# Three-hop graph network: hop 0's scores one step later, partial sums and first-half sums spread, half of the dense part beside hop 0's first half

**Profiler page.** How to read it: one execution, slowest core, us unless ns; L and a number is a source line. 1 busy time by engine, 2 the same in 40 slices (tenths; PEclk the granted TensorE clock), 3 DMA queues, 4 the chain that set the end, 5 groups by cost and what they waited for, 6 DMA issues and landing times. The chain is left out here.

```text
span 2318.0 us, 23791 instructions
## 1 busy us (share of the span) xinstructions
PE 1118.9 (48%) x5076; PEld 910.3 (39%) x5076; DVE 1377.4 (59%) x6337; ACT 804.8 (35%) x2503; POOL 1436.9 (62%) x1415
## 2 busy tenths in 40 slices
PE   0000255555855455844026598664304669766530
PEld 0000144334744344833014386563203448556420
DVE  8888644444144654287666527548756652965980
ACT  0000144442244544066334316236534322512430
POOL 1000677774435657677767756777777775774776
PEclk9999966565565766555557869656558777865555
DMA  9200333332112333144467636224448653843661
GB/s 372 78 0 0 114 102 108 108 98 74 55 64 81 105 102 109 42 157 170 159 208 230 194 96 187 83 91 165 168 147 267 211 155 111 263 134 101 228 214 35
DMA packets 152747, 312.05 MB, mean 135 GB/s; under 512 B 35456, under 2 KB 40990, under 8 KB 152476
## 3 DMA queue, kind: packets, MB, share of 16 engines
q1 hardware_dynamic: 100604, 202.11, 25.8%
q0 software_dynamic: 44800, 82.81, 12.3%
q10 hardware_dynamic: 7200, 25.60, 2.8%
HBM read 175.45 MB, written 143.35 MB: 138 GB/s over the span
## 5 line engine op out<-in xcount | busy, mean ns | idle before, releaser
L481 POOL DMA_INDIRECT tr<-ntab_d,tidx x400 | 404.0, 1010 | 170.4 <-issue 119.3
L514 POOL DMA_INDIRECT ntab_d<-rt,lidx x400 | 418.7, 1047 | 143.8 <-issue 122.6
L481 POOL DMA_INDIRECT tr<-in_x_dram,tidx x200 | 194.4, 972 | 407.6 <-DVEq L686 236.3
L1207 PE MATMUL ps<-rt,wr 128*128 128x128 f32 x1200 | 262.1, 395 | 242.2 <-DVE wr L843 208.5
L1033 ACT ACTIVATE sqj<-ps,invc 128x128 bf16<-128x128 f32 x600 | 213.1, 374 | 364.3 <-PE ps L1207 362.5
L1207 PEld LDWEIGHTS ps<-rt,wr 128*128 128x128 f32 x1200 | 234.4, 294 | 267.0 <-DVE wr L843 228.5
L1146 PE MATMUL ps<-ident,rt 128*128 128x128 f32 x600 | 131.6, 359 | 341.2 <-DVE rt L895 307.7
L514 POOL DMA_INDIRECT out_dram<-rt,lidx x200 | 211.9, 1059 | 88.1 <-issue 60.6
L843 DVE TENSOR_SCALAR wr<-segbc,lcol,wcol 128x128 f32<-128x128 uint8 x600 | 170.2, 366 | 122.3 <-PE ps L1207 122.3
L481 POOL DMA_INDIRECT xr<-in_x_dram,hidx x200 | 202.1, 1011 | 62.3 <-issue 61.7
L1153 PE MATMUL ps<-rtT,kw 128*128 128x512 f32 x300 | 227.8, 852 | 21.1 <-ACT thT L1005 18.7
(11 more groups left out here) (226 smaller groups left out, 2146.8 us busy)
## 6 DMA issues: line engine op xcount, KB each, us to landing
agg_d<-rt SPq DMA_DIRECT2D x100, 256.0 KB
relr<-rel_d SPq DMA_DIRECT2D x100, 256.0 KB, 3.6
xr<-agg_d SPq DMA_DIRECT2D x100, 256.0 KB, 2.8
hr<-in_x_dram SPq DMA_DIRECT2D x49, 512.0 KB, 3.7
out_dram<-hr SPq DMA_DIRECT2D x49, 512.0 KB
ntab_d<-thT ACTq DMA_DIRECT2D x50, 500.0 KB, 6.1
rel_d<-relr SPq DMA_DIRECT2D x50, 256.0 KB, 2.2
acc_d<-xr SPq DMA_DIRECT2D x50, 256.0 KB, 2.7
```

The source lines that it names most:

```text
L481: G.indirect_dma_start(out=buf[:, (g % TS) * GT + t, :], out_offset=None, in_=table[:, :], in_offset=bass.IndirectOffsetOnAxis(ap=idx[:, g ...
L514: G.indirect_dma_start(out=(out if h == HOPS - 1 else ntab_d)[:, :], out_offset=bass.IndirectOffsetOnAxis(ap=lidx[:, g * GT + t:g * GT + t ...
L1207: ins = T.matmul(ps[B_T + j % 2][:, t, :], wr[:, (j % 2) * GT + t, :], rt[:, j * GT + t, :], start=True, stop=True)
```

**Old kernel.**

- median of 3 runs: 2319.81 us (2319.1 to 2327.13)
- profiled execution: 2320.21 us
- its span in the trace: 2318.0 us
- PE / PE weight load busy: 1118.9 / 910.3 us
- DVE busy: 1377.4 us (59%)
- ACT busy: 804.8 us (35%)
- POOL busy: 1436.9 us (62%)
- indirect DMA instructions on POOL: 1400

**Task.**

```python
h = relu(layernorm(x))                       # x: 50000 x 128, f32
# 25000 edges (src, dst, etype); head = src, tail = dst, rel = edge_emb[etype]
agg, out = h, 0
for _ in range(3):
    t = agg[tail]
    left, right = agg[head] @ q_w, tanh(rel * t @ k_w)
    att = sum(left * right, axis=1)
    w = segment_softmax(att, head)           # over the edges of one head node
    agg = segment_sum(w * rel * t, head) / max(count, 1)
    agg = agg / max(norm(agg), 1e-12)
    out = out + agg + h
return x + out
```

**Patch.** In hop 0 the scores of a unit are computed two steps after its gather instead of one (one step more than before), and the relation products are placed between the turns of two groups. The first half's parts go 34 tiles a step in hop 0 (before 50) and 10 in hops 1 and 2 (before 20); in hops 1 and 2 one group of sums goes into every second step instead of every step. Five groups of first-half sums then stand ahead of the second softmax; the second half's parts are cut into pieces, one ahead of each of the remaining first-half sums. Sums are scaled 6 groups behind instead of 5. The dense part's first 26,624 rows are done in 13 chunks of 2048 rows, one in each of the first 13 steps of hop 0, in the still unused second half of `rt`; the other 23 chunks of 1024 rows stand beside the sums of hops 0 and 1 and the edges of hop 1, none behind a hop and none in hop 2.

```diff
 RS = 4
 GH = NG // 2
 NB = 5
+LAG = NB + 1
+DE = 16
+NDE = 13
+XE = 3
+EROWS = P * DE
 SC = 256
 LOGN = 15
 DC = 8
 DROWS = P * DC
-ND = -(-N // DROWS)
+ZC = 1000
+NZ = N * D // (P * ZC)
+ND = -(-(N - NDE * EROWS) // DROWS)
...
 UNITS = [[g for g in (h + 2 * k, h + 2 * k + 1) if g < h + GH] for h in (0, GH) for k in range((GH + 1) // 2)]
 NU = len(UNITS)
-STEPS = [NU + 1, NG + 3, NG + 3]
-SOFT_AT = [NU // 2, GH + 2, GH + 2]
-CARRY_AT = [SOFT_AT[0] + 2, SOFT_AT[1] + 7, SOFT_AT[2] + 7]
+STEPS = [NU + 2, NG + 3, NG + 3]
+SOFT_AT = [NU // 2 + 1, GH + 2, GH + 2]
+PARTS = [34, 10, 10]
+CARRY_AT = [SOFT_AT[h] + (h > 0) + -(-Q // PARTS[h]) + 1 for h in range(HOPS)]
 def parts_at(h, s):
     n = s - SOFT_AT[h] - (h > 0)
-    each = Q // 2 if h == 0 else Q // 5
-    return range(n * each, (n + 1) * each) if 0 <= n < Q // each else range(0)
+    return range(max(n * PARTS[h], 0), max(min((n + 1) * PARTS[h], Q), 0))
 def sums_at(h, s):
     n = s - CARRY_AT[h]
-    first, each = (0, 2) if h == 0 else (1, 1)
-    n -= first
-    if n < 0 or s >= STEPS[h] - (h == 0):
+    if n < 0 or s >= STEPS[h] - 1:
         return range(0)
-    return range(min(n * each, GH), min((n + 1) * each, GH))
+    if h == 0:
+        return range(min(2 * n, GH), min(2 * n + 2, GH))
+    return range(n // 2, n // 2 + 1) if n % 2 == 1 else range(0)
+def sums_first(h):
+    return sum(len(sums_at(h, s)) for s in range(STEPS[h]))
+def sums_before(h):
+    return range(sums_first(h), min(sums_first(h) + 5, GH))
 def sums_left(h):
-    return range(sum(len(sums_at(h, s)) for s in range(STEPS[h])), GH)
-ZC = 1000
-NZ = N * D // (P * ZC)
+    return range(sums_before(h).stop, GH)
+def parts_left(h, j):
+    left = sums_left(h)
+    each = -(-Q // len(left))
+    n = j - left.start
+    return range(n * each, min((n + 1) * each, Q))
...
+        xe = [rt[:, Q + w * DE:Q + (w + 1) * DE, :] for w in range(XE)]
+        he = rt[:, Q + XE * DE:Q + (XE + 1) * DE, :]
...
         dense_at = {}
-        dense_behind = {}
         chunks = iter(range(ND))
-        for h in range(HOPS):
-            if h > 0:
-                for k in range(8 if h == 1 else 9):
-                    dense_at["edges", h, 3 * k] = next(chunks)
-            if h < HOPS - 1:
-                for k in range(8):
-                    dense_at["sums", h, GH + 3 * k] = next(chunks)
-                dense_behind[h] = [next(chunks) for k in range(8)]
+        for k in range(8):
+            dense_at["sums", 0, GH + 3 * k] = next(chunks)
+        for k in range(7):
+            dense_at["edges", 1, 3 * k] = next(chunks)
+        for k in range(8):
+            dense_at["sums", 1, GH + 3 * k] = next(chunks)
         assert next(chunks, None) is None
         def dense_rows(a, c):
-            r0 = min(c * DROWS, N - DROWS)
+            r0 = min(NDE * EROWS + c * DROWS, N - DROWS)
             return a[r0:r0 + DROWS, :].rearrange("(p j) f -> p j f", p=P)
+        def early_rows(a, c):
+            return a[c * EROWS:(c + 1) * EROWS, :].rearrange("(p j) f -> p j f", p=P)
...
+            def load_early(c):
+                if c < NDE:
+                    if c >= XE:
+                        sp.wait_ge(s_oe[c % XE], 16 * (c // XE))
+                    sp.dma_start(xe[c % XE], early_rows(x, c)).then_inc(s_xe[c % XE], 16)
+            def store_early(c):
+                sp.wait_ge(s_de, c + 1)
+                sp.dma_start(early_rows(out, c), xe[c % XE]).then_inc(s_oe[c % XE], 16)
+            load_early(0)
...
             def sums(h, j):
                 if h == HOPS - 1:
-                    if j >= 3:
-                        load_last(j - 3)
+                    if j >= LAG - 2:
+                        load_last(j - LAG + 2)
                 else:
-                    if j >= NB:
-                        store_agg(h, j - NB)
+                    if j >= LAG:
+                        store_agg(h, j - LAG)
                     dense("sums", h, j, 1)
...
             def sums(h, j):
                 weights(h, j)
-                if j >= NB:
-                    if j % NB == 0:
-                        norms(h, j // NB - 1)
-                    scale(h, j - NB)
+                if j >= LAG:
+                    if (j - LAG) % NB == 0:
+                        norms(h, (j - LAG) // NB)
+                    scale(h, j - LAG)
                 dense("sums", h, j, 1)
+            def early_out(c):
+                dve.wait_ge(s_he, c + 1)
+                V.scalar_tensor_tensor(flat2(xe[c % XE]), flat2(he), 3.0, flat2(xe[c % XE]), ALU.mult, ALU.add).then_inc(s_de, 1)
...
                     if h == 0:
-                        between = []
-                        unit, old = UNITS[s] if s < NU else [], UNITS[s - 1] if s > 0 else []
+                        unit = UNITS[s] if s < NU else []
+                        old = UNITS[s - 1] if 0 < s <= NU else []
+                        older = UNITS[s - 2] if s > 1 else []
                         for i, g in enumerate(unit):
                             dve.wait_ge(s_t[g % TS], t_value(0, g))
                             for t in range(GT):
                                 j = (g % TS) * GT + t
                                 ch.note(V.bn_stats(stats[:, i * GT + t, :], tr[:, j, :]))
                                 ch.note(V.bn_stats(stats[:, (2 + i) * GT + t, :], xr[:, j, :]))
+                        if s < NDE:
+                            dve.wait_ge(s_xe[s % XE], 16 * (s // XE + 1))
+                            for t in range(DE):
+                                ch.note(V.bn_stats(stats[:, 4 * GT + t, :], xe[s % XE][:, t, :]))
                         ch.join()
+                        between = []
+                        for g in older:
+                            between += scores(0, g)
                         if old:
-                            dve.wait_ge(s_lh, s)
+                            between += [lambda: dve.wait_ge(s_lh, s)]
                         between += [lambda g=g: product(0, g) for g in old]
                         between += [lambda g=g: types_hot(g) for g in unit]
                         between += [lambda g=g: base_rows(g) for g in old]
-                        for g in old:
-                            between += scores(0, g)
+                        if 0 < s <= NDE:
+                            between += [lambda: early_out(s - 1)]
                         if unit:
-                            layer_norm(stats, lns, 4 * GT, s_ln, between)
+                            layer_norm(stats, lns[s % 2], 4 * GT + (DE if s < NDE else 0), s_ln, between)
                         else:
                             for work in between:
                                 work()
                         carries(h, 0)
                     for j in sums_at(h, s):
                         sums(h, j)
+                for j in sums_before(h):
+                    sums(h, j)
                 softmax(h, 1)
                 for j in sums_left(h):
                     sums(h, j)
                 carries(h, 1)
                 for j in range(GH, NG):
                     sums(h, j)
+                scale(h, NG - LAG)
                 norms(h, NG // NB - 1)
                 for j in range(NG - NB, NG):
                     scale(h, j)
                     ch(V.tensor_copy(ucol[:, :], col(1)))
                     to_pe()
                     ch(V.tensor_copy(qwT[:, D:D + 1], col(2)))
-                    old = None
-                    for c in dense_behind[h]:
-                        dense_in(c, [lambda c=old: dense_out(c)] if old is not None else [])
-                        old = c
-                    dense_out(old)
...
+            def related(g):
+                act.wait_ge(s_rel, g + 1)
+                if g >= RS:
+                    act.wait_ge(s_rs[g % RS], 16 * (g // RS))
+                    act.wait_ge(s_rt, g - RS + 1)
+                A.copy(ring(relr, g, RS), ps[B_REL][:, :, :]).then_inc(s_rele, 1)
...
                     if h == 0:
-                        if s > 0:
-                            for g in UNITS[s - 1]:
-                                turned(0, g)
-                            for g in UNITS[s - 1]:
-                                tanh(0, g)
-                        if s < NU:
+                        unit = UNITS[s] if s < NU else []
+                        old = UNITS[s - 1] if 0 < s <= NU else []
+                        for g in old:
+                            turned(0, g)
+                        for i in range(2):
+                            if i < len(old):
+                                tanh(0, old[i])
+                            if i < len(unit):
+                                related(unit[i])
+                        if unit:
                             act.wait_ge(s_ln, s + 1)
                             if s >= 2:
                                 act.wait_ge(s_att, UNITS[s - 2][-1] + 1)
-                            for i, g in enumerate(UNITS[s]):
```

(94 more changed lines are left out.)

**Outcome.** Change in run time: +0.31%.

The changed kernel took 2332.69 us (median of 40 runs, 2314.47 to 2346.29) against 2324.55 us for the kernel before (40 runs); the ratio is 1.0031, 95% interval 1.0018 to 1.0044. The forecast was 2215 us.

The account below looks back on a forecast made before the run. POOL's issue of indirect transfers was taken as the bound, so the change pays only by filling holes in it; 80 - 15 + 5 + 28 + 10 - 10, about 100 us, gave 2215 us, from 2150 to 2275.

Parts of the forecast that it names:

- The cost of the early dense part: Hop 0's first half: 16 activations and 16 statistics added a step, ACT still fitting; 1 us a step, 13 to 15 us lost.
- the scores a step later: Hop 0's second half: with 34 products a step, it should give back some 80 us of 108 us idle.
- Hop 0's second half: POOL's largest hole, 550 to 900 us, 108 us idle; later scores and 34 products a step give back some 80 us.
- The tail of hop 0: Second-half products, 42.8 us in one piece, now go between sums; in hop 0 about 10 us come back.
- A gain of 28 us in hop 2 less 10 in both: Hop 2 gets 25 to 30 us back from products between sums; fewer ready sums in hops 1 and 2 lose 10.
- The 5 us forecast for dense chunks that no longer stand behind a hop: Dense chunks no longer behind the hops save about 5 us.
- The strongest counter-case named beforehand: Hop 0: ACT chain loses 68 us, second half gives 20 back; DVE eats hop 2's gain; 2350 us; slower 0.07.

**Why the prediction was wrong.**

The forecast was 2215 us, some 105 us below the kernel before (its terms add up to 98); the changed kernel took 2332.69 us, 0.3% more than before (interval 0.2 to 0.4%). The main cause: hop 0's first half, which was bound by POOL's gathers alone, became bound by a circle through the ring of gathered rows, and grew from 263 to 329 us. With the early dense part left out and the scores put back behind the base rows, the same 200 gathers took 260 us and the kernel 2237.72 us (a kernel that leaves 26,624 rows of the dense part out). Of the 102 us between the forecast sum and the two profiled executions, 51 are this stage, 23 hop 0's second half and 30 its scatters; hops 1 and 2 together came 2 us better than forecast.

- **The cost of the early dense part was read from ACT's busy time (16 activations a step that "still fit", 1 us a step, 13 to 15 us in all), and its 16 statistics on DVE were named but priced at nothing. This is the step that failed; with the place of the scores the stage lost 66 us, over 5 us a step.** Leaving the early part out gave 52 to 62 us back in the first half, and 64 us of the whole kernel. ACT did have room: it was busy 173 of the 329 us. The question to ask was what POOL waits for: the slot of five groups back, which is free only after DVE's base rows are stored. DVE's part, from the landing of the gathers to the end of the base rows, went from 6.4 to 11.8 us, because 16 statistics (3.2 us) and eight scores (2.6 us, measured with the scores put back behind the base rows) now came first. The turn was 9.7 us of gathers, 2.5 landing, 11.8 DVE and 2.7 store, some 27 us, over the 20 us that POOL needs. With one statistic instead of 16, and all ACT work kept, the 200 gathers took 299 us; without the early part at all, 277 us.
- **The forecast took "the scores a step later" as a gain alone.** In the change they also moved ahead of the product and the base rows on DVE. In the first half that order costs 17 us without the early part (277 to 260) and at least 7 with it (329 to 322), where the gathers then ran into the early chunk's multiply-add; in the second half it costs 12 to 17 us (309 to 297 with the early part, 307 to 290.5 without). Putting it back in the complete kernel gave 2301.19 us, 0.8% faster than the kernel before.
- **Hop 0's second half: 80 us were expected back, 57 came (366 to 309 us).** The mechanism was right in part. Partial sums of 34 tiles a step instead of 50 are 14 us of it. 12 to 17 us of what is missing is the order named above. The rest of the gain was not taken apart, and some of it is work moved and not saved: four groups of first-half sums went from this stage into the next.
- **The tail of hop 0: 10 us were expected back, 20 were lost (288 to 309 us).** The forecast had counted the partial sums as spread between sums, but only two groups of sums were left there, so the 100 tiles stayed in two lumps of 50, 45 us of PE in which POOL ran dry for 26.9 us. With seven groups to share them the stage still took 305 us: the lump alone is not the cause of the 20 us. The partial sums began 80 us after the last gather instead of 65, behind five groups of first-half sums where the kernel before had none; that this is the cause is likely and not shown.
- **Hops 1 and 2 came out about as forecast in sum, by luck.** A gain of 28 us in hop 2 less 10 in both was expected; hop 1 won 19 us and hop 2 only 6. Hop 1's gathers took 278 instead of 295 us, although POOL waited 15.3 us for the first scaled rows; how much of that the thinner first-half partial sums gave was not tested, and the stage took 274 to 290 us in other runs. In hop 2 the hole was mostly moved: the kernel before waited 27.5 us once for scaled rows, ahead of its 61st scatter, the changed one 20.9 us ahead of the first and 9.1 later. The scatters took 281 instead of 300 us, but the gathers up to the first of them 291 instead of 278. The 5 us forecast for dense chunks that no longer stand behind a hop were not measured apart.

```profile
2010.83 0.95 POOL L527 DMA_INDIRECT tr<-ntab_d,tidx  x1 [0.30 <-issue]
2032.68 1.02 POOL L562 DMA_INDIRECT out_dram<-rt,lidx  x1 [20.91 <-DVE rt L921]
```

These two rows of the changed kernel's POOL timeline, its last gather of hop 2 and its first scatter into the output, are that hand-over.

The strongest counter-case named beforehand put the loss of the first half at 68 us, 26 us a step, through a chain on ACT, and the kernel at 2350 us with only 20 us back in the second half. The size of the first half's loss came (66 us, 27 us a step), but by luck: the circle ran through DVE. The chances were 0.88 for faster and 0.05 for within half a per cent, which is what came.

**What to carry to other kernels.**

When work is added beside a stage that one engine's issue rate bounds, adding up busy shares is not enough: write down the turn of the buffer ring (issue, landing, every instruction in program order up to the one that frees the slot, store) and compare it with the pace of the bounding engine. In an in-order queue put what frees a buffer first, and work that nobody waits for soon (here scores and the statistics of another stream) behind it. Then look at what the freed engine will run beside: here 7 of the 34 us expected in the first half came, because gathers and a long multiply-add met. A stage at its bound has nothing to win and can hide a loss of the size of the gain elsewhere, so compare stage by stage.

**What the runs showed of the hardware.**

- A gather issued by GpSimd while VectorE runs a long operation with two SBUF inputs takes longer: 2.98 us beside a 128x2048 f32 multiply-add of 2.29 us, against 0.94 us. In the complete kernel with the scores put back behind the base rows, 13 gathers from 300 to 560 us took over 1 us, 17 us more than their usual time together, and all 13 overlapped a product or that multiply-add. The changed kernel, where POOL was waiting when the multiply-add ran, had none in that time, and in the turn shown its gathers beside 16 statistics in a row (one SBUF input each) took 0.94 to 0.95 us. The kernel before had 21, most of 1.0 to 1.6 and none over 2.2 us, each overlapping a product or base rows of 0.7 us. The Trainium skill, page "SBUF — State Buffer", section "SBUF: two separate sides", says that VectorE and GpSimd share a pair of ports held exclusively for a whole instruction, also by a VectorE operation with two SBUF inputs when GpSimd reads SBUF; the trace agrees, with 2.98 against 0.94 us.
- Rows land well after the instruction that gathers them has ended: 1.5 us without the early chunks' traffic (105 GB/s), and 1.5 to 4.8 us, 2.5 in the median, with it (161 GB/s). The Trainium skill, page "Perfetto Trace Analysis", section "DMA Instruction — SWDGE (GPSIMD)", says that the profiler's end of such an instruction is that of descriptor generation, not of the movement of data; the trace agrees, since VectorE went on waiting for the rows for those 1.5 to 4.8 us.
